# One scan over both halves of a group, and C rows spread by DMA, in the state space layers

**Profile.** The page is one execution under the profiler, slowest core; times in us unless marked ns, Lnnn a source line. Parts: engine busy times, 40 slices in busy tenths (PEclk is TensorE's granted clock), DMA queues, the critical chain, the costliest instruction groups (busy, mean ns, idle before and its releaser), DMA issues. The chain is left out here.

```text
span 2338.7 us, 27223 instructions
## 1 busy us (share of the span) xinstructions
PE 1841.1 (79%) x8349; PEld 661.6 (28%) x8349; DVE 1915.3 (82%) x3076; ACT 1222.2 (52%) x1742; POOL 1170.2 (50%) x1121
## 2 busy tenths in 40 slices
PE   4684687887888888787887558468998999999996
PEld 4672122222222222222221347312222222222222
DVE  6432699999999999999999753469999899899991
ACT  0222555566565555556554012106776777677774
POOL 2571777777767777887868047422201401320101
PEclk9996787777878787777786579758999999899998
DMA  6112422233332322233330301220020020020000
GB/s 162 35 51 63 103 56 50 62 72 73 73 67 61 73 62 48 57 70 73 73 73 1 108 24 51 62 76 21 19 79 25 18 88 19 18 87 25 19 20 13
DMA packets 117711, 130.40 MB, mean 56 GB/s; under 512 B 30990, under 2 KB 66626, under 8 KB 117570
## 3 DMA queue, kind: packets, MB, share of 16 engines
q1 hardware_dynamic: 94054, 115.16, 21.0%
q0 software_dynamic: 5120, 10.50, 1.6%
q10 hardware_dynamic: 18396, 3.03, 0.8%
HBM read 67.68 MB, written 24.64 MB: 39 GB/s over the span
## 5 line engine op out<-in xcount | busy, mean ns | idle before, releaser
L829 POOL TENSOR_TENSOR mamba_dBu<-mamba_u_rep,mamba_Bs 128x1024 f32<-128x1024 f32 x256 | 600.0, 2354 | 177.3 <-DVE mamba_hs L1184 173.5
L1864 DVE TENSOR_REDUCE tail_top<-tail_ps_m 128x1 f32<-128x512 f32 x1024 | 638.1, 683 | 57.2 <-PE tail_ps_m L1748 50.4
L1625 ACT ACTIVATE tail_pT<-tail_ps_s 128x1024 f32<-128x1024 f32 x512 | 505.0, 1022 | 234.2 <-PE tail_ps_s L1759 234.1
L950 ACT ACTIVATE mamba_psA<-mamba_dt_rep,weights_aneg 128x512 f32<-128x512 f32 x512 | 349.6, 688 | 437.5 <-DVE mamba_hs L1184 434.5
L1065 PE MATMUL mamba_psY<-mamba_hC,weights_sel_y 128*64 128x512 f32 x1024 | 362.8, 799 | 66.7 <-DVE mamba_hC L1193 66.7
L1748 PE MATMUL tail_ps_m<-tail_ks,tail_qs 48*128 48x512 bf16 x1024 | 349.1, 404 | 72.6 <-DVE tail_top L1864 35.0
L1184 DVE TENSOR_TENSOR_SCAN mamba_hs<-mamba_psA,mamba_dBu 128x512 f32<-128x512 f32 x256 | 298.5, 1208 | 38.8 <-POOL mamba_dBu L829 19.5
L1184 DVE TENSOR_TENSOR_SCAN mamba_hs<-mamba_psA,mamba_state,mamba_dBu 128x512 f32<-128x512 f32 x256 | 314.3, 1269 | 11.4 <-ACT mamba_psA L950 3.1
L1193 DVE TENSOR_TENSOR mamba_hC<-mamba_hs,mamba_psC 128x1024 f32<-128x1024 f32 x256 | 306.2, 1196 | 0.4 <-DVE mamba_hs L1184 0.4
L1759 PE MATMUL tail_ps_s<-tail_qs,tail_ks 51*128 51x512 bf16 x1024 | 295.7, 389 | 1.2 <-ACT tail_pT L1625 1.1
L1549 POOL CAST tail_peak_part<-tail_peak_row 16x128 bf16<-16x128 f32 x32 | 8.9, 280 | 539.8 <-DVEq L1877 539.8
(11 more groups left out here) (269 smaller groups left out, 2134.8 us busy)
## 6 DMA issues: line engine op xcount, KB each, us to landing
mamba_Bs<-b_rows SPq DMA_DIRECT2D x32, 1024.0 KB, 10.0
mamba_u_rep<-mamba_xc SPq DMA_DIRECT2D x64, 256.0 KB
mamba_dt_rep<-mamba_part SPq DMA_DIRECT2D x128, 128.0 KB, 2.3
moe_w<-in_L_ffn_W_dram SPq DMA_DIRECT2D x16, 512.0 KB, 9.1
q_rows<-tail_part SPq DMA_DIRECT2D x24, 256.0 KB, 3.4
tail_qs<-q_rows SPq DMA_DIRECT2D x64, 96.0 KB, 2.5
tail_ks<-k_rows SPq DMA_DIRECT2D x64, 96.0 KB, 2.5
k_rows<-tail_part SPq DMA_DIRECT2D x18, 256.0 KB, 4.0
```

The costliest lines, as they stand in the source:

```text
L829: pool.tensor_tensor(dBu[:, g % B_RING], u_rep[:, k, 2 * h:2 * h + 2, :], Bs[:, k, p:p + 1, :].broadcast_to([P, 2, W]), ALU.mult).then_inc ...
L950: act.activation(psA[:, n % A_RING], dt_rep[:, u % 2, q], ACT.Exp, scale=aneg[:, layer(u), p, q:q + 1]).then_inc(s["dA"], 1)
L1625: act.activation(pT[:, t % 2, j, :], ps_s[:, j, :], ACT.Exp, scale=SCALE).then_inc(s["prob"], 1)
L1864: v.tensor_reduce(top[:, g % 2, j, q, c:c + 1], bank(("max", k, m)), AX.X, ALU.max).then_inc(s["read_v"], 1)
```

**Timings so far.**

| | before |
|---|---|
| median of 3 runs | 2347.64 us (2346.39 to 2349.88) |
| profiled execution | 2340.6 us, its span 2338.7 us |
| VectorE (DVE) busy | 1915.3 us (82%) |
| TensorE (PE) busy | 1841.1 us (79%) |
| ScalarE (ACT) busy | 1222.2 us (52%) |
| GpSimd (POOL) busy | 1170.2 us (50%) |
| scans of the state space stage | first starts at 252.0 us, last at 1291.8 us |

**Reference program.**

```python
A = -jnp.exp(A_log)
dA = jnp.exp(dt[..., None] * A)
dBu = (dt * xc)[..., None] * Bm[:, :, None, :]

def step(h, inp):
    dA_t, dBu_t, C_t = inp
    h = dA_t * h + dBu_t
    y = jnp.einsum('ben,bn->be', h, C_t)
    return (h, y)
h0 = jnp.zeros((Bn, D_INNER, D_STATE), dA.dtype)
_, ys = jax.lax.scan(step, h0, (...))
y = ys.transpose(1, 0, 2) + xc * Dp
```

**Patch.** One scan instruction of 1024 elements replaces two of 512: psA holds both halves side by side, and the decay at the first token of each half is zero, so that nothing passes from one half to the next. Where a state is carried in, ScalarE works out the decay of the first token by itself and adds decay times state to the first token of dBu. C rows go to DRAM with the B rows and come back by broadcast DMA into a buffer Cs in SBUF, in two parts per unit; Bs has one buffer loaded in two parts instead of two buffers. psA takes four PSUM banks in place of three, and psC, its matmuls and their selection matrix are gone. The product with C is a SCALAR_TENSOR_TENSOR with the scalar 1.0, with both operands in SBUF, in place of a TENSOR_TENSOR.

```diff
-    A_RING, B_RING, H_RING, Y_RING = 3, 3, 2, 3
+    A_RING, B_RING, H_RING, Y_RING = 2, 3, 2, 3
+    PARTS = 2
+    EACH = PAIRS // PARTS
+    USES = GROUPS // PARTS
...
-        Bs = mem.sb("Bs", [P, 2, PAIRS, W])
+        Bs = mem.sb("Bs", [P, PAIRS, W])
+        Cs = mem.sb("Cs", [P, PAIRS, W])
         yz = mem.sb("yz", [P, HALVES, W])
...
+        first_decay = mem.sb("first_decay", [P, PAIRS, 2 * HALVES])
+        psA = mem.ps("psA", [P, A_RING, 2, W])
...
+            def spread(u, of, dst, part, landed):
+                rows = slice(EACH * part, EACH * part + EACH)
+                for r in range(2):
+                    sp.dma_start(dst[64 * r:64 * r + 64, rows],
+                                 b_rows[u, of:of + 1, rows, r, :].broadcast_to([64, EACH, W])).then_inc(landed[part], 16)
...
-                sp.dma_start(b_rows[u].rearrange("p r t -> (p r) t"), dblS[B0:B0 + N, k]).then_inc(s["b_stored"], 16)
-                sp.wait_ge(s["b_stored"], 16 * (u + 1))
-                for r in range(2):
-                    sp.dma_start(Bs[64 * r:64 * r + 64, k],
-                                 b_rows[u:u + 1, :, r, :].broadcast_to([64, PAIRS, W])).then_inc(b_landed[k], 16)
+                for n0, rows in ((B0, b_rows[u, 0]), (C0, b_rows[u, 1])):
+                    sp.dma_start(rows.rearrange("p r t -> (p r) t"), dblS[n0:n0 + N, k]).then_inc(s["b_stored"], 16)
+                sp.wait_ge(s["b_stored"], 32 * (u + 1))
+                if u:
+                    sp.wait_ge(s["dBu"], GROUPS * (u - 1) + USES)
+                spread(u, 0, Bs, 0, b_landed)
+                if u:
+                    sp.wait_ge(s["hC"], GROUPS * (u - 1) + USES)
+                spread(u, 1, Cs, 0, c_landed)
...
+                if u:
+                    sp.wait_ge(s["dBu"], GROUPS * u)
+                spread(u, 0, Bs, 1, b_landed)
+                if u:
+                    sp.wait_ge(s["hC"], GROUPS * u)
+                spread(u, 1, Cs, 1, c_landed)
...
-                if i == 0:
-                    pool.wait_ge(b_landed[k], 32 * n)
+                if i % USES == 0:
+                    pool.wait_ge(b_landed[i // USES], 32 * (u + 1))
                 if g >= B_RING:
-                    pool.wait_ge(s["scan"], 2 * (g - B_RING + 1))
+                    pool.wait_ge(s["scan"], g - B_RING + 1)
                 pool.tensor_tensor(dBu[:, g % B_RING], u_rep[:, k, 2 * h:2 * h + 2, :],
-                                   Bs[:, k, p:p + 1, :].broadcast_to([P, 2, W]), ALU.mult).then_inc(s["dBu"], 1)
+                                   Bs[:, p:p + 1, :].broadcast_to([P, 2, W]), ALU.mult).then_inc(s["dBu"], 1)
...
+                    if chunk(u):
+                        if i == 0:
+                            act.wait_ge(s["carried"], 2 * GROUPS * (u // 2))
+                        for q in range(2 * i, 2 * i + 2):
+                            last = act.activation(first_decay[:, :, q], aneg[:, layer(u), :, q], ACT.Exp,
+                                                  scale=dt_rep[:, u % 2, q, 0:1])
+                        last.then_inc(s["first_decay"], 1)
+                if g >= A_RING:
+                    act.wait_ge(s["scan"], g - A_RING + 1)
                 for j in range(2):
-                    n = 2 * g + j
-                    if n >= A_RING:
-                        act.wait_ge(s["scan"], n - A_RING + 1)
                     q = 2 * h + j
-                    act.activation(psA[:, n % A_RING], dt_rep[:, u % 2, q], ACT.Exp,
+                    act.activation(psA[:, g % A_RING, j, 1:W], dt_rep[:, u % 2, q, 1:W], ACT.Exp,
                                    scale=aneg[:, layer(u), p, q:q + 1]).then_inc(s["dA"], 1)
+            def carry(g):
+
+                u, i, p, h = at(g)
+                if chunk(u):
+                    act.wait_ge(s["first_decay"], HALVES * (u // 2) + h + 1)
+                    act.wait_ge(s["saved"], saves(g - GROUPS))
+                    act.wait_ge(s["dBu"], g + 1)
+                    for j in range(2):
+                        token = dBu[:, g % B_RING, j, 0:1]
+                        act.activation(token, first_decay[:, p, 2 * h + j:2 * h + j + 1], ACT.Identity,
+                                       scale=state[:, i, j:j + 1], bias=token).then_inc(s["carried"], 1)
+
             def save(g):
-                act.wait_ge(s["scan"], 2 * g + 2)
+                act.wait_ge(s["scan"], g + 1)
                 act.activation(state[:, g % GROUPS], hs[:, g % H_RING, :, W - 1], ACT.Copy).then_inc(s["saved"], 1)
...
                     decay(slot + 1)
+                    carry(slot + 1)
...
-            def spread_C(u, p):
-                pe.wait_ge(s["dbl"], u + 1)
-                pe.matmul(psC[:, 0], sel_c[C0:C0 + N, p].rearrange("n a b -> n (a b)"), dblS[C0:C0 + N, u % 2],
-                          start=True, stop=True).then_inc(s["C_mm"], 1)
-
...
-            def scan(g, j):
+            def scan(g):
                 u, i, p, h = at(g)
-                n = 2 * g + j
-                if j == 0:
+                if chunk(u):
+                    v.wait_ge(s["carried"], 2 * (GROUPS * (u // 2) + i) + 2)
+                else:
                     v.wait_ge(s["dBu"], g + 1)
-                    if g >= H_RING:
-                        v.wait_ge(s["hC"], g - H_RING + 1)
-                        if chunk((g - H_RING) // GROUPS) == 0:
-                            v.wait_ge(s["saved"], saves(g - H_RING))
-                if chunk(u):
-                    first = state[:, i, j:j + 1]
-                    v.wait_ge(s["saved"], saves(g - GROUPS))
-                else:
-                    first = 0.0
-                v.wait_ge(s["dA"], n + 1)
-                v.tensor_tensor_scan(hs[:, g % H_RING, j], psA[:, n % A_RING], dBu[:, g % B_RING, j], first, ALU.mult,
+                if g >= H_RING:
+                    v.wait_ge(s["hC"], g - H_RING + 1)
+                    if chunk((g - H_RING) // GROUPS) == 0:
+                        v.wait_ge(s["saved"], saves(g - H_RING))
+                v.wait_ge(s["dA"], 2 * g + 2)
+                v.tensor_tensor_scan(hs[:, g % H_RING].rearrange("p j t -> p (j t)"),
+                                     psA[:, g % A_RING].rearrange("p j t -> p (j t)"),
+                                     dBu[:, g % B_RING].rearrange("p j t -> p (j t)"), 0.0, ALU.mult,
                                      ALU.add).then_inc(s["scan"], 1)
             def read_out(g):
                 u, i, p, h = at(g)
-                v.wait_ge(s["scan"], 2 * g + 2)
-                v.wait_ge(s["C_mm"], PAIRS * u + p + 1)
+                v.wait_ge(s["scan"], g + 1)
+                if i % USES == 0:
+                    v.wait_ge(c_landed[i // USES], 32 * (u + 1))
                 if g >= Y_RING:
                     v.wait_ge(s["y_mm"], g - Y_RING + 1)
-                v.tensor_tensor(hC[:, g % Y_RING], hs[:, g % H_RING], psC[:].broadcast_to([P, 2, W]),
-                                ALU.mult).then_inc(s["hC"], 1)
+                v.scalar_tensor_tensor(out=hC[:, g % Y_RING], in0=hs[:, g % H_RING], scalar=1.0,
+                                       in1=Cs[:, p:p + 1, :].broadcast_to([P, 2, W]), op0=ALU.mult,
+                                       op1=ALU.mult).then_inc(s["hC"], 1)
...
-                for j in range(2):
-                    scan(slot, j)
+                scan(slot)
```

More of the change, by code:

```diff
@@ L522, in __init__ @@
         self.sel_y = mem.sb("sel_y", [P, 64])
-        self.sel_c = mem.sb("sel_c", [self.C0 + self.N, self.PAIRS, 2, 64])
         self.edge = mem.sb("edge", [P, 5])
@@ L569, in on_pool @@
         pool.memset(self.sel_y[:], 0.0).then_inc(self.made, 1)
[L570 to L573, removed]
+        pool.wait_ge(self.made, 1)
         for q in range(2):
@@ L576, in on_pool @@
                                base=-64 * q, pattern=[[-1, 64]], channel_multiplier=1).then_inc(self.made, 1)
-            pool.wait_ge(self.made, 4 + q)
+            pool.wait_ge(self.made, 2 + q)
         pool.wait_ge(self.loaded, 16 * 7 * self.LAYERS)
@@ L681, in mamba_stage @@
         wT, xpT, dtpT, owT, diag = weights.wT, weights.xpT, weights.dtpT, weights.owT, weights.diag
-        sel_y, sel_c, edge, ln_edge = weights.sel_y, weights.sel_c, weights.edge, weights.ln_edge
+        sel_y, edge, ln_edge = weights.sel_y, weights.edge, weights.ln_edge
         bn8 = mem.sb("bn8", [P, BT, 6])
@@ L713, in mamba_stage @@
         state = mem.sb("state", [P, GROUPS, 2])
-        psA = mem.ps("psA", [P, A_RING, W])
-        psC = mem.ps("psC", [P, 1, W])
+        first_decay = mem.sb("first_decay", [P, PAIRS, 2 * HALVES])
+        psA = mem.ps("psA", [P, A_RING, 2, W])
         psY = mem.ps("psY", [P, HALVES, W])
@@ L718, in mamba_stage @@
         names = ("own zero_pad aggr8 guess8 rstd8 norm8 last8 aggr guess pool_own rstd hn hT_mm hT conv xc dbl_mm dbl dt_mm v_read e_exp e_ln "
-                 "m square base dt u z_mm z z_silu b_stored dA dBu scan saved C_mm hC y_mm yz diag out_mm r").split()
```

(25 more changed lines are left out.)

**Effect.** Run time went up by 4.5%.

The changed kernel took 2449.04 us (median of 4 runs, 2447.78 to 2452.16) against 2347.01 us of the kernel before in the same comparison, a ratio of 1.0452, 95% interval 1.0433 to 1.0472: 102 us more. It was forecast slower, at 2503 us with a range of 2430 to 2600. The profiled execution has a span of 2446.9 us.

The account below looks back on a forecast made before the run. Bound: GpSimd and VectorE's products with two SBUF operands taking turns, at least 1122 us for the stage. Slots of 3.75 instead of about 3.6 us plus GpSimd's other work put the loss at 155 us: 2503 us, range 2430 to 2600.

Parts of the forecast that it names:

- the exclusion: State space stage: VectorE instructions with two SBUF operands and GpSimd exclude each other, so 307 us of products cannot overlap GpSimd.
- The floor: State space stage: GpSimd and VectorE's two-SBUF-operand instructions one after the other need 1122 us, 74 us more than the stage.
- a slot: Per group: 2.35 us dBu hiding a scan, 1.2 us product and two hand-overs, 3.75 us instead of about 3.6.
- two hand-overs: Between GpSimd's dBu and VectorE's product in each slot: some 0.1 us at each of the two.
- GpSimd's 195 us of work other than dBu: State space stage: GpSimd work beyond dBu, 795 less 600 us, now mostly adds instead of fitting in gaps.
- The wide scan: VectorE: one double-length scan instead of two saves 0.1 to 0.2 us per group, 25 to 50 us over 256.
- The carried state on ScalarE: The carried state becomes two small ScalarE operations that fit ScalarE's slack; no time was put on it.
- The other side: Product with C: its constant-scalar form leaves GpSimd alone, only shorter scans remain, 2318 us; chance of faster 0.09.

**Why the prediction was right, and where terms were mis-sized.**

**The main cause.** Moving the C rows from PSUM to SBUF gave VectorE's product two operands in SBUF, and in these traces such an instruction and a GpSimd operation that reads SBUF do not run beside each other; whichever comes first holds the other up. The 256 products went from 306.2 to 454.3 us, and the kernel from 2347.01 to 2449.04 us. With only that operand taken from PSUM again (a zero token, C values left out), DMA, wide scan, carry and instruction form unchanged, the products took 306.0 us, dBu (GpSimd's product of inputs and B rows) went back from 2914 to 2358 ns, and the time to 2347.69 us. With the two short scans put back and C in SBUF the kernel took 2477.44 us, so the wide scan is not the cause.

The Trainium skill, page "SBUF — State Buffer", section "Who interferes with whom", states that a VectorE instruction with two SBUF inputs contends with a GpSimd instruction that reads SBUF, and its section "SBUF: two separate sides" that of two such instructions the one that starts first keeps the other fully blocked. The traces agree in both orders: a product issued 0.13 us behind a GpSimd operation took 3.28 us instead of 1.20, and a dBu issued 0.16 us behind a product took 3.24 instead of 2.35.

**Named ahead from one instruction.** The prediction read the exclusion from a four-element GpSimd operation in the kernel before, which took 1.10 us instead of 0.20 beside a VectorE instruction with two operands in SBUF. That step held.

**The floor held.** The prediction added GpSimd's 794.75 us, 307 us of products and 20 us of a softplus step to 1122 us for the two in turn, 74 us above the stage of 1048 us, as the least that the stage would take. It took 1150.9 us, and the loss was 102 us. That their sum matters was seen by taking 32 GpSimd operations out, 75 us: 54 us less in the changed kernel, and 2338.36 against 2342.13 us, inside the noise, in the kernel before. But the sum is a floor and not the time: without those 75 us it is 1047 us, and the stage took 1100.7 us.

**The mis-sized terms.** The prediction took a slot (one scan and one product) as dBu, product and two hand-overs of 0.1 us in a row, with the scan hidden under dBu: 3.75 us instead of about 3.6. Over 256 slots that is 38 us, which leaves 117 of the forecast 155 us for GpSimd's 195 us of work other than dBu. Both terms were too large.

That chain of dBu and product does not set the slot. Where nothing holds the product up, VectorE's own scan and product do, 2.29 + 1.20 us: such a slot measured 3.50 us, against 3.54 us in a first chunk and 3.66 us in a second chunk before. dBu is issued 0.16 us behind the product, waits for it and then lies under the scan, ending 0.09 us ahead of the next product, so that the hand-overs cost nothing that shows. But only 86 of the 256 slots ran so.

The loss came from the places where GpSimd has other work than dBu and falls behind: its part of the softplus and the layer norm of the next unit, and the weighting of its inputs. There a product is held up by as much as 2.1 us. Of the 147.1 us by which the products were held up in all, 115.3 us are waits for a dBu that was already running, and 20.9 us for the weighting. Five of the sixteen slots of a unit hold 94.0 of the 107.5 us by which the stage grew, and the other eleven 13.5 us, 0.08 us each where 0.15 us was forecast. So GpSimd's other work cost at most some 94 us instead of 117, the slot itself less than the 38 us put on it, and the whole 102 us instead of 155.

**The wide scan.** One scan of 1024 elements in place of two of 512 was to save 25 to 50 us, and did at the lower end. The scans' busy time fell by 27.6 us, and putting the short ones back cost 28 us, which would have been nothing had the scan been hidden under dBu. The carried state on ScalarE, counted as fitting its slack, did: VectorE waited 2.9 us for it in all in the changed kernel. It waited 12.9 us with the product's operand in PSUM.

**The other side.** The prediction's strongest rival, that the product with a constant scalar would leave GpSimd alone, for 2318 us, is refuted for two SBUF operands: the same form took 1775 ns in the mean with both in SBUF and 1196 ns with one in PSUM. That a kernel with the operand in PSUM and two softplus steps moved ahead of the product took 2315.45 us, close to 2318, is in part luck: its stage was 20.8 us shorter than before, not the 30 us of the rival, and its timing rests on a reordering that the rival did not have.

**What to carry to other kernels.**

Before an operand of a VectorE instruction moves from PSUM to SBUF, look whether GpSimd reads SBUF beside it, and add GpSimd's busy time over the stage and that of the VectorE instructions which then have two operands in SBUF. If the sum is above the stage's length, the difference is about the least that the move costs (74 us here, measured 102), even if the matmuls or buffers it saves are real. Such blocking shows as longer durations and not as idle time, so compare the mean, the median and the greatest duration of an unchanged line before and after. A few tenths of a microsecond in the order of two engines decide who is blocked; moving two short instructions ahead of their neighbour was worth about as much here (25 us in the stage) as the wide scan.

**What the runs showed that was not expected.**

- The minimum from SBUF to SBUF, a TENSOR_SCALAR with a single tensor operand, is held up in the same way: 0.69 us in the kernel before in 14 of 15 cases, where no dBu was running, and 2723 ns in the mean with the product's operand in PSUM, where in 14 of 15 cases it came 0.07 to 0.17 us behind a dBu. It cost 29 us over 15 instructions, as much as the wide scan gained. The Trainium skill, page "SBUF — State Buffer", section "Who interferes with whom", lists `tensor_scalar` in its two-port modes among the operations that contend; 0.69 us for 1024 elements, against 1.2 us for a product of as many, fits such a mode.
- The scan, with one operand in PSUM and one in SBUF, is not held up: 2255 to 2292 ns over all 256, with a dBu on GpSimd during 222 of them.
- The wide scan takes 2286 ns, two short ones 2.34 us from start to end, or 2.46 us with a carried state. Of the 27.6 us saved in busy time, 314.3 - 298.5 = 15.8 us are the state operand and the other 11.8 us the instruction saved.
- The carry works on one column per partition and took 372 ns in the median, while ScalarE's copy of the states, two columns, took 188 ns in the trace before. With 256 of them it is 84 us of ScalarE, off the path here.
